# Two transformer layers on eight cores: another order of the same 668 work items

## The chip, the cores and the metric
The kernel runs on the 8 cores of one Trainium2 chip. Each core computes two of the 16 batches, with no exchange between cores. The time is the device time of the slowest core in microseconds (us). A core has TensorE (PE) for matmuls and transposes, VectorE (DVE), ScalarE (ACT) and GpSimd (POOL), and SyncE (SP), which issues nearly all DMAs here. Each works through its own list of instructions in order, and semaphores make one wait for another.

## The reference
For each batch of 512 tokens x 128 features, two layers of the form x + attention(LN(x)) + ffn(LN(x)) are computed, cut here to what matters:

```python
x = L0_attn_x
xn = _layernorm(x, axis=-1)
x = x + _L0_attn_ref(xn, ...) + _L0_ffn_ref(xn, ...)
xn = _layernorm(x, axis=-1)
x = x + _L1_attn_ref(xn, ...) + _L1_ffn_ref(xn, ...)
```

There are three attentions with 16 heads of width 8: a = 0, causal with a distance bias (in `_L0_attn_ref`); a = 1, causal, with rotary keys and queries from a latent (in `_L0_ffn_ref`, which then runs a mixture of 4 experts); a = 2, over all keys, with q and k from a hyperbolic map of x and a tanh network (in `_L1_attn_ref`). `_L1_ffn_ref` is a router that takes 8 of 32 experts and one shared expert.

## The kernel before
The work of a core is cut into 668 items, 334 for each batch. An item is a tuple such as `("st", b, u, g, pair, s)`: kind, batch b, and which part. Each engine's program is one loop `for item in ORDER:` that emits what this engine does for the item and nothing where it has no share. So `ORDER` sets the order on each engine, not a time; items of two engines that share nothing may change places without effect.

The kinds that the prediction speaks of:
- `ln`, `xn`, `zT`, `qk0`, `v0`, `latln`, `latn`, `q1`, `latT`, `k1`, `q1hi`, `k1hi`, `v1`: norms and projections of layer 0. DVE computes the statistics (L1084), the rests of q and k (L1131, L1134) and, for batch 0, the rope products (L1152, L1153); ACT the scaled copies (L869), the copies to bf16 (L917) and half of the copies of the bias table (L430, at `v0` of batch 0 and `q1` of batch 1); POOL the rope of batch 1 and the sums (L1428 to L1430). q and k are stored to DRAM in three bf16 parts and loaded back stacked (`qst`, `kst`) for the scores.
- `mx`: one tile of scores on PE (L595, with bias or mask added by matmuls, L609), whose row maximum DVE takes (L1158). Four to eight form a unit u of eight heads: units 0 and 3 are a = 0, units 1 and 2 are a = 1, units 4 and 5 are a = 2. `mrow` turns a unit's maxima into rows (PE L721, ACT L957, SP L498), which the scores of that unit wait for.
- `st`: a tile of transposed scores (PE L622) and its exponential on ACT (L973) into `probs`, a ring of four. For a = 0 DVE adds the bias in PSUM first (L1175), except for the twelve tiles of batch 0, unit 0 ("late" tiles): ACT copies them out (L969), POOL adds the bias (L1477), ACT exponentiates (L895).
- `pv`: values times probabilities (PE L650). After its last step the result is copied to `oq` (L420 on ACT, L421 on DVE for unit 5), and `fin` transposes it (PE L737) and normalises it (DVE). The next copy to `oq` waits for this `fin`, and the next group's first `pv` waits for the copy.
- `woT`, `wo`: output projections. `moe0` (PE L770, L772; ACT L1006 or DVE L1243) with `down0` (L783), and `moe1` (PE L835, L836; ACT L1056), `glu` (DVE L1339), `comb` (POOL L1502) with `down1` (L846): the experts.
- `ln1`, `xn1`, `hT`, `gate1`, `hid`, `met`, `logm`, `vT`, `qk2`: the chain that makes the inputs of a = 2. `vT` transposes (PE L574), `qk2` multiplies (PE L819, L820), ACT copies the high part of k (L1037), DVE takes the rest (L1314), POOL splits it (L404 to L1389), SP stores and loads; then unit 4's `mx` can start.

PSUM tiles of the paired kinds (`mx`, `st`, `moe0`, `q1`, `k1` and others) go round three double banks in the order of `ORDER`, so PE waits at each for the reader of the tile three before it. The string `TURNS` holds one letter for each turn: c chain, m `mx` and `mrow`, s `st`, p `pv` and `fin`, d `down`; a capital means batch 1. Within a letter the sequence is fixed. The positions of slots, rings and semaphore counts are worked out from `ORDER`.

Of the kernel before, what the change touches and what calls it, by code (L numbers as in the profile page):

```python
# [74 lines left out]
def value_items(u):  # L75
# [16 lines left out]


TURNS = (
    "ccccCcCccCcCCmcmmCcmCmmccmMCmcmMMCmMCMmMCmMCmMMMssMmsmsmmpmsspsMmmMpmspMMMpmMmCMsMMssMmMsMppSSSpSSPS"
    "PsmsPmsmsMmpsmsmSpSpSSPSPpsSPsmmPmspssmPMspSMpmSSpSMMmPSmSPmsMPsMsMspsmsmpSMSPpMmSpSPSSmPsmMPssPMsps"
    "mMsMpMMpSpSMcMSScmmMmPSSPMScMPScmSSPPSScssPPcsspPcssdMCcCpMMpssdcCpdCssdcCMppsscSSpdcSdSpcdCcdcccPPS"
    "ScDCCcDSSSPDCccCcccDCPcDSSPcDSPPCPCCDDCCcCmCcccmCCCdcCCcccccCcccccccddcccmmdCdCmmdcccccmcCcCcmddmmmc"
    "dcccccCccccccdCdmmcmdccccccMMdccCMdMMcdccmCddCMMcCMDDcCCCCCCmCDCMCMCCmCDmmmDCMCCCCmsDDsMDsMspMMCCCCC"
    "CCCmsCpDsMsDsmMpmsmpmsDpsmCspsmspmsCCCCCCCCsMpMDSMpMSSDmSPSCMSPpSMPSmSDSmPSmCCCCCCCCPSPMSMSCPmMSMSMP"  # L100
    "sMPMssDMspsMspsMspssPpMssppssspspSSpSSPSSPSpSPSSPcSPSPSScPSPSDPDPCCC"
)


# [1480 lines left out]
```

## Time and profile before

| What | us |
|---|---|
| median of the three runs | 491.17 |
| lowest, highest run | 490.36, 495.05 |
| the profiled execution | 491.74 |
| its span on the slowest core (6) | 489.8 |
| spans of all cores | 482.5 to 489.8 |
| PE busy on core 6 | 437.6 (89%) |
| DVE, ACT, POOL busy on core 6 | 324.9, 274.3, 155.8 |

The span runs from the first to the last instruction of a core; the device time of that execution is 1.94 us more. Busy shares are means over stages with different limits.

### The profile page before, as it was taken

What the parts mean: (1) busy time and instruction counts of PE and PEld (TensorE: products, weight loads), DVE (VectorE), ACT (ScalarE), POOL (GpSimd) and SP (SyncE); (2) the same over time, 40 slices, a digit from 0 to 9 for tenths busy, and PEclk for the clock granted to TensorE, in tenths of its full rate; (3) what the DMA queues carried; (4) which work ended last, traced back from release to release, by engine and by line L of the source; (5) the groups of instructions that cost most, each with busy time, mean ns of one, the idle gap of its engine ahead of it and who ended that gap; (6) DMA issues with size and microseconds to landing.
All of it is one profiled execution on the core that took longest, in us unless ns stands there. A gap on an engine that the chain in (4) does not pass through costs nothing.

```text
span 489.8 us, 8486 instructions; the slowest of 8 cores (482.5 to 489.8 us)
## 1 busy us (share of the span) xinstructions
PE 437.6 (89%) x3082; PEld 186.3 (38%) x3082; DVE 324.9 (66%) x581; ACT 274.3 (56%) x398; POOL 155.8 (32%) x240
## 2 busy tenths in 40 slices
PE   6688968688989899999999969999999999989992
PEld 5355533423344543443443335334343323222121
DVE  3997685968787875663646358678768676766132
ACT  4752265467887775544254435422222787879972
POOL 4467574422243350200220413574333313030011
PEclk9885555759999999999999998999999999999998
DMA  7766549630513000000000361767162100000000
GB/s 197 262 194 185 140 117 288 228 68 3 104 31 65 4 3 1 2 3 1 0 1 1 129 129 31 206 200 171 23 177 87 55 13 0 3 1 1 3 21 22
DMA packets 30513, 38.81 MB, mean 79 GB/s; under 512 B 3516, under 2 KB 24896, under 8 KB 29568
## 3 DMA queue, kind: packets, MB, share of 16 engines
q1 hardware_dynamic: 29416, 37.76, 27.7%
q10 hardware_dynamic: 1056, 0.52, 0.4%
q8 instruction: 24, 0.39, 0.3%
q14 instruction: 17, 0.14, 0.1%
HBM read 27.98 MB, written 10.09 MB: 78 GB/s over the span
## 4 chain that ended last, share of the span: by engine, by line
PE 44%; issue 6%; DVE 6%; ACT 5%; POOL 3%; DMA 2%; SPq 0%; POOLq 0%; DVEq 0%; ACTq 0%
PE PS L650 7%; PE PS L846 5%; PE PS L835 4%; PE PS L770 4%; PE PS L783 4%; PE PS L622 4%; PE PS L836 4%; DVE nmax L1158 3%; ACT probs L973 3%; PE PS L595 2%; PE PS L579 2%; PE PS L574 1%; PE PS L737 1%; PE PS L804 1%; DMA kst<-scratch_parts 1%
## 5 line engine op out<-in xcount | busy, mean ns | idle before, releaser
L1158 DVE TENSOR_REDUCE nmax<-PS 128x2 f32<-128x1024 f32 (+3 forms) x152 | 171.8, 1163 | 39.3 <-PE PS L609 22.8
L973 ACT ACTIVATE probs<-PS 128x1024 f32<-128x1024 f32 (+1 forms) x148 | 132.8, 945 | 40.0 <-DVE PS L1175 24.2
L595 PE MATMUL PS<-kst,qst 48*128 48x512 bf16 (+3 forms) x384 | 65.7, 364 | 12.4 <-DVE nmax L1158 4.9
L622 PE MATMUL PS<-qst,kst 50*128 50x512 bf16 (+3 forms) x384 | 56.9, 346 | 6.8 <-DVE nmax L1158 4.1
L650 PE MATMUL PS<-probs,vb 128*9 128x512 f32 (+3 forms) x512 | 55.1, 514 | 2.5 <-ACT probs L973 1.5
L1363 POOL TENSOR_TENSOR st<-st,const 128x4 f32<-128x4 f32 x34 | 23.6, 705 | 75.2 <-ACT zb L986 49.1
L1485 POOL TENSOR_SCALAR_AFFINE_SELECT probs<-probs 128x256 f32<-128x256 f32 x64 | 25.3, 409 | 53.0 <-ACT probs L973 52.1
L595 PEld LDWEIGHTS PS<-kst,qst 48*128 48x128 bf16 x384 | 20.1, 99 | 52.7 <-issue 21.2
L1502 POOL TENSOR_TENSOR t<-t,biasT 128x512 f32<-128x512 f32 x22 | 27.8, 1270 | 34.1 <-DVE t L1339 26.1
L622 PEld LDWEIGHTS PS<-qst,kst 50*128 50x128 bf16 x384 | 15.8, 96 | 58.2 <-issue 20.6
L1056 ACT ACTIVATE t<-PS 128x512 f32<-128x512 f32 x24 | 14.3, 597 | 41.7 <-PE PS L836 39.3
L1175 DVE TENSOR_TENSOR PS<-PS,biasT 128x512 f32<-128x512 f32 (+1 forms) x48 | 27.4, 624 | 14.0 <-PE PS L622 13.9
L835 PE MATMUL PS<-zaT,gw 128*128 128x512 f32 x64 | 33.8, 610 | 0.2
L836 PE MATMUL PS<-zaT,uw 128*128 128x512 f32 x64 | 32.7, 592 | 0.0
L650 PE MATMUL PS<-probs,va 128*9 128x512 f32 (+3 forms) x256 | 26.4, 520 | 5.5 <-ACT probs L895 4.2
L770 PE MATMUL PS<-zaT,up 128*128 128x512 f32 x64 | 30.5, 599 | 0.0
L1502 POOL TENSOR_TENSOR rq<-rq,biasT 128x512 f32<-128x512 f32 x10 | 12.7, 1269 | 51.7 <-DVE rq L1339 51.6
L1339 DVE TENSOR_TENSOR t<-t,PS 128x512 f32<-128x512 f32 x24 | 16.4, 686 | 14.1 <-ACT t L1056 13.4
L846 PE MATMUL PS<-t,dw 128*128 128x512 f32 x44 | 23.5, 623 | 0.0
L1477 POOL TENSOR_TENSOR probs<-probs,biasT 128x512 f32<-128x512 f32 (+1 forms) x16 | 17.9, 1133 | 15.1 <-ACT probs L969 15.1
L609 PE MATMUL PS<-identb,biasR 64*128 64x64 bf16 x448 | 19.8, 208 | 0.0
L609 PEld LDWEIGHTS PS<-identb,biasR 64*128 64x128 bf16 x448 | 17.2, 106 | 5.5 <-issue 2.9
(259 smaller groups left out, 633.6 us busy)
## 6 DMA issues: line engine op xcount, KB each, us to landing
biasT<-scratch_weights SPq DMA_DIRECT2D x64, 128.0 KB, 3.4
qst<-scratch_parts SPq DMA_DIRECT2D x24, 192.0 KB, 3.6
kst<-scratch_parts SPq DMA_DIRECT2D x24, 192.0 KB, 4.5
biasT<-in_rel_t SPq DMA_DIRECT2D x2, 1024.0 KB, 10.3
scratch_parts<-q SPq DMA_DIRECT2D x5, 384.0 KB, 4.6
scratch_parts<-k SPq DMA_DIRECT2D x5, 384.0 KB, 2.7
scratch_parts<-q SPq DMA_DIRECT2D x5, 256.0 KB, 4.2
scratch_parts<-k SPq DMA_DIRECT2D x5, 256.0 KB, 2.8
```

What stands on the lines that cost most here:

```text
L595: mm = nc.tensor.matmul(PS[:, place + i, c - keys:c], stack_of(m.qst, i)[:, s, hl // 2, qt * 128:(qt + 1) * 128], stack_of(m.kst, i)[:, s, ...
L609: mm = nc.tensor.matmul(PS[:, place + i, k0:k0 + 64], table, identb[rows, 64 * i:64 * i + 64], start=False, stop=(half == 1 and kt == near ...
L622: mm = nc.tensor.matmul(PS[:, ring + i, c:c + T - q0], stack_of(m.kst, i, ROWS + MAX_PARTS)[:, u % 2, hl // 2, kt * 128:(kt + 1) * 128], s ...
L650: mm = nc.tensor.matmul(PVT[32 * j:32 * j + DH + 1, q0:T], v[:, kt, 8 * hf + 4 * g + j, :], probs[:, tile, j % 2, c:c + T - q0], start=(kt ...
L770: nc.tensor.matmul(PS[:, r + i, :], up0[:, 2 * n + i, :], m.z2T, start=True, stop=False)
L835: nc.tensor.matmul(PS[:, r, :], gw, m.hT, start=True, stop=True)
L836: nc.tensor.matmul(PS[:, r + 1, :], uw, m.hT, start=True, stop=True).then_inc(sem["full"], 1)
L846: nc.tensor.matmul(ACC, lhs, m.hid1[p % HIDDEN], start=(n == HT), stop=(n == HT - 1))\
L973: act.activation(probs[:, n % 4, :, 0:w], PS[:, r:r + 2, 0:w], ACT.Exp, scale=1.0 if a == 0 else RSQ8).then_inc(free, 2)
L1158: dve.tensor_reduce(m.nmax[:, s, qt].rearrange("p (n i) -> p i n", i=2) [:, :, heads[0] // 2:heads[-1] // 2 + 1], PS[:, place:place + 2, 0 ...
L1175: last = dve.tensor_tensor(PS[:, r:r + 2, c:c + w], PS[:, r:r + 2, c:c + w], biasT[:, h:h + 2, 0:w], ALU.add)
L1502: pool.tensor_tensor(hidden, hidden, weights[:, place], ALU.mult).then_inc(e["weighted"], 1)
```

## The change
Only the string `TURNS` differs: which stream gives the next item at each of the 668 turns. Every item, instruction and DMA is still there, once. 327 turns have another letter, and 384 items stand at another place: 230 by one place, 73 by two. The largest move is `down1` of batch 1, tile 14, 24 places earlier. ACT's table loads are 15 in both orders. Two lines of the diff:

```diff
-    "ccccCcCccCcCCmcmmCcmCmmccmMCmcmMMCmMCMmMCmMCmMMMssMmsmsmmpmsspsMmmMpmspMMMpmMmCMsMMssMmMsMppSSSpSSPS"
+    "cccCccCcccCCCcmmCcCmcmmcCmMmcmmCMmMmCMMmCMmmMmCmMMssMsMmMmspsMssMpMsMpmMpmpsCMMMmMssmsmMMMppSSSSpSPS"
...
-    "sMPMssDMspsMspsMspssPpMssppssspspSSpSSPSSPSpSPSSPcSPSPSScPSPSDPDPCCC"
+    "sMPCsMsMspsMspMsspssPpMspspssspspSSSpDSSPSSPSPSpSPcSPSPSScPSPSDPPCCC"
```

Moves in words, beside the three places shown below: `qk0` of batch 0 stands behind `ln` of batch 1 instead of ahead of it. `fin` of batch 1, unit 0, group 0 stands at place 114 instead of 122, where the copy to `oq` that waits for it stands at 119 in both. Near the end, `down1` of batch 1, tile 14 comes at place 637 instead of 661, tile 15 changes places with the last `pv`, and `fin` of batch 0, unit 5, group 1 comes four items later.

First place, PE at the start of layer 0 (about 33 to 40 us). L687 and L688 are `q1` of batch 1, L700 and L701 are `k1` of batch 0; L595 with L609 are maxima of batch 0, unit 0. Before:

```order
L687 MATMUL PS<-zbT,W 128x512
L688 MATMUL PS<-zbT,W 128x512
L595 MATMUL PS<-kst,qst 128x384 x2
L609 MATMUL PS<-identb,biasR 128x64 x8
L595 MATMUL PS<-kst,qst 128x256 x2
L609 MATMUL PS<-identb,biasR 128x64 x8
L595 MATMUL PS<-kst,qst 128x256 x2
L609 MATMUL PS<-identb,biasR 128x64 x8
L700 MATMUL PS<-rk,W1k 128x512
L701 MATMUL PS<-rk,W1k 128x512
```

After, the same engine and place:

```order
L687 MATMUL PS<-zbT,W 128x512
L688 MATMUL PS<-zbT,W 128x512
L595 MATMUL PS<-kst,qst 128x128 x2
L609 MATMUL PS<-identb,biasR 128x64 x4
L595 MATMUL PS<-kst,qst 128x128 x2
L609 MATMUL PS<-identb,biasR 128x64 x4
L595 MATMUL PS<-kst,qst 128x128 x2
L609 MATMUL PS<-identb,biasR 128x64 x4
L595 MATMUL PS<-kst,qst 128x128 x2
L609 MATMUL PS<-identb,biasR 128x64 x4
L700 MATMUL PS<-rk,W1k 128x512
L701 MATMUL PS<-rk,W1k 128x512
```

`k1` now follows `q1` with one paired tile between them (the four 128-wide pieces are one item) instead of two whole tiles between, so it no longer takes the double bank that `q1` used; the maxima of 384 and 256 columns come behind it.

Second place, PE at the first scores (about 59 to 66 us). L622 are the late scores of batch 0, unit 0, L595 with `causal` the maxima of batch 0, unit 1, with `biasR` those of batch 1, unit 0. Before:

```order
L609 MATMUL PS<-identb,biasR 128x64 x8
L595 MATMUL PS<-kst,qst 128x384 x2
L609 MATMUL PS<-identb,biasR 128x64 x8
L595 MATMUL PS<-kst,qst 128x384 x2
L609 MATMUL PS<-identb,biasR 128x64 x8
L622 MATMUL PS<-qst,kst 128x512 x4
L595 MATMUL PS<-kst,qst 128x256 x2
```

After:

```order
L595 MATMUL PS<-kst,qst 128x128 x2
L609 MATMUL PS<-identb,causal 128x64 x4
L595 MATMUL PS<-kst,qst 128x384 x2
L609 MATMUL PS<-identb,causal 128x64 x4
L595 MATMUL PS<-kst,qst 128x384 x2
L609 MATMUL PS<-identb,causal 128x64 x4
L595 MATMUL PS<-kst,qst 128x512 x2
L609 MATMUL PS<-identb,biasR 128x64 x8
L595 MATMUL PS<-kst,qst 128x384 x2
L609 MATMUL PS<-identb,biasR 128x64 x8
L622 MATMUL PS<-qst,kst 128x512 x4
L595 MATMUL PS<-kst,qst 128x384 x2
```

Between `mrow` of batch 0, unit 0 and its first scores stood five maxima; now eight stand there, four of unit 1 having come ahead and one of batch 1 gone behind.

Third place, ACT around `qk2` of batch 0 (about 264 to 277 us). L973 are exponentials of batch 1, unit 3, L1033 is the copy of `vT`, L1037 and L1039 are the high parts of k and q:

```order
 L1033 ACTIVATE zbT0<-PS 128x512
 L973 ACT_TABLE_LOAD
-L973 ACTIVATE probs<-PS 128x1024
-L973 ACTIVATE probs<-PS 128x2x256
+L973 ACTIVATE probs<-PS 128x2x256 x2
 L1037 ACTIVATE k3<-PS 128x512
 L1039 ACTIVATE q3<-rq0 128x512
-L973 ACTIVATE probs<-PS 128x2x256
```

The exponential of 1024 columns that stood between the table load and L1037 has gone twelve places ahead, to before the table changes to the one of L1030, and one of 512 columns has come from behind. On PE the same move puts four matmuls more ahead of `gate1`, one pair of `down0` ahead of `vT`, and its `fin` behind it.

## Rows read from the trace of the kernel before
**Rows 1.** Spans and mean granted clock, the fastest and the slowest core.
```profile
core 0: 482.5 us, clock 0.948
core 6: 489.8 us, clock 0.916
```
**Rows 2.** Page, core 6 in 40 slices of 12.2 us: granted clock in tenths.
```profile
PEclk9885555759999999999999998999999999999998
```
**Rows 3.** Core 6 in windows: width, then PE, PEld, DVE, ACT, POOL busy, clock.
```profile
24.00:60.00 36.00, 31.65 (x304) 19.39 (x305) 28.42 (x50) 14.09 (x24) 23.01 (x25) 0.64 0.61 177
60.00:112.00 52.00, 40.41 (x420) 17.10 (x416) 37.80 (x46) 30.32 (x39) 24.74 (x22) 0.58 0.55 165
300.00:454.00 154.00, 151.05 (x645) 51.77 (x644) 111.54 (x160) 85.16 (x105) 45.61 (x41) 1.00 0.28 77
```
**Rows 4.** Timeline, the first matmuls of moe0, core 0, then core 6.
```profile
177.45 1.99 PE L770 MATMUL PS<-zaT,up 128*128 128x512 f32 x4
```
```profile
184.06 1.98 PE L770 MATMUL PS<-zaT,up 128*128 128x512 f32 x4
```
**Rows 5.** Timeline of core 6 at the start (start, duration; in brackets the idle before).
```profile
15.92 0.86 DVE L1084 BATCH_NORM_STATS2 bst<-xt 128x6 f32<-128x128 f32 x4
...
16.69 2.12 ACT L430 ACTIVATE biasR<-biasT 64x1024 bf16<-64x1024 f32 x2
...
18.06 1.38 DVE L430 CAST biasR<-biasT 64x1024 bf16<-64x1024 f32 x2
...
21.12 1.28 ACT L869 ACTIVATE za<-xn,st 128x128 f32<-128x128 f32 x4 [1.41 <-DVE xn L1093]
```
**Rows 6.** Timeline of core 6, 30 to 50 us.
```profile
38.36 1.48 PE L700 MATMUL PS<-rk,W1k 64*128 64x512 f32 x2 [0.99 <-ACT t L936]
...
43.27 0.61 PE L595 MATMUL PS<-kst,qst 48*128 48x512 bf16 x2 [1.08 <-DMA kst<-scratch_parts]
```
```profile
42.95 1.26 POOL L1430 TENSOR_TENSOR t<-t 128x512 f32<-128x512 f32 x1 [0.83 <-DVE t L1153]
```
**Rows 7.** Timeline of core 6, first scores and maxima, 59 to 85 us.
```profile
59.81 5.22 DVE L1158 TENSOR_REDUCE nmax<-PS 128x2 f32<-128x1024 f32 x5 [2.89 <-PE PS L609]
...
80.99 4.35 DVE L1158 TENSOR_REDUCE nmax<-PS 128x2 f32<-128x1024 f32 x4 [4.41 <-PE PS L609]
```
```profile
67.20 2.49 POOL L1477 TENSOR_TENSOR probs<-probs,biasT 128x512 f32<-128x512 f32 x2
```
**Rows 8.** Timeline of core 6, the first pv behind the late fin.
```profile
122.56 1.04 PE L650 MATMUL PS<-probs,va 128*9 128x512 f32 x8 [0.47 <-ACT oq L420]
```
**Rows 9.** Timeline of core 6, from xn1 to unit 4, batch 0.
```profile
240.03 1.11 DVE L1093 TENSOR_SCALAR xn<-xt,mv,st 128x128 f32<-128x128 f32 x4 [0.23 <-POOL st L1363]
...
245.41 0.66 PE L574 MATMUL PS<-ident,xn 128*128 128x128 f32 x4
...
264.68 0.63 PE L574 MATMUL PS<-ident,zb 128*128 128x128 f32 x4 [0.53 <-DVE zb L1306]
...
269.32 1.02 PE L820 MATMUL PS<-zbT,W 128*128 128x512 f32 x2
269.81 1.51 ACT L973 ACTIVATE probs<-PS 128x1024 f32<-128x1024 f32 x2
...
271.21 0.60 ACT L1037 ACTIVATE k<-PS 128x512 bf16<-128x512 f32 x1
...
288.64 0.39 PE L595 MATMUL PS<-kst,qst 48*128 48x512 bf16 x2 [2.00 <-DMA kst<-scratch_parts]
```
**Rows 10.** Timeline of core 6, the last 36 us.
```profile
454.01 13.22 ACT L973 ACTIVATE probs<-PS 128x1024 f32<-128x1024 f32 x14 [0.23 <-PE PS L622]
...
459.90 1.05 PE L650 MATMUL PS<-probs,vb 128*9 128x512 f32 x8 [0.39 <-DVE oq L421]
...
473.45 1.13 PE L846 MATMUL PS<-t,dw 128*128 128x512 f32 x2
...
475.46 1.05 PE L650 MATMUL PS<-probs,vb 128*9 128x512 f32 x8 [0.88 <-ACT probs L973]
```

More of the change, by code:

```diff
@@ L94 @@
 TURNS = (
-    "ccccCcCccCcCCmcmmCcmCmmccmMCmcmMMCmMCMmMCmMCmMMMssMmsmsmmpmsspsMmmMpmspMMMpmMmCMsMMssMmMsMppSSSpSSPS"
[L96 to L100, printed above, removed]
-    "sMPMssDMspsMspsMspssPpMssppssspspSSpSSPSSPSpSPSSPcSPSPSScPSPSDPDPCCC"
+    "cccCccCcccCCCcmmCcCmcmmcCmMmcmmCMMmMCmMMCmMmmmCmmMMssMsMmmspsMssMpMsMpmMpmpsCMMMmMssmsmMMMppSSSSpSPS"
+    "mPsmPssmMmpsmsPsSpSpSSSpPmsSPmsmPsmpssmPMsSpmSpSSmMMmSPmPMSspMsMPssMpPmsmpsSSpMmSSpMSPSmPsmMPsPsMsps"
+    "mMsMpMMpSSpMMcSScmMmPMSPmScSPMScmSSPPcSSssPPcsspPcsdMCcsCpMdMssdcCpssdCcpCMppsscSSdpcdcdSpCcdccSCPcS"
+    "SPcDCcDSSDPSSCccCcccCDDcPSSPcPDCPCPDCDCCCcmCccmcCCCdCccCccccCccccccdccccdCmdmdmCmcmdccccmcccCmcCmddc"
+    "ccmccccdCcCcdccdmcmmdcccccMcdMcCcMdMMdcccmCCddMMMDccDCCCmCCMCCCCDMCMCDCCmmDmmCCCCCCmsDDsMDsMspMMCCCC"
+    "CCCmsCpDMssDsmpMmsmpsmsDpCmspsmspmsCCCCCCCsMCDpSMSpMSmDSMSPMSPpSMPSmSDCSmPSmCCCCCCCPCSPMSDSMPmSMMPSM"
+    "sMPCsMsMspsMspMsspssPpMspspssspspSSSpDSSPSSPSPSpSPcSPSPSScPSPSDPPCCC"
 )
```

## The prediction
> **What bounds the kernel now.** I read the cores first [rows 1]: the eight spans differ by 7.3 us, and the longer one has the lower clock. Then the slices [rows 2]: PE's clock is at or near its lower level in slices 3 to 8, a little low at slice 24, and full nearly everywhere else. The windows [rows 3] say the same in us. From 300 to 454 us PE is busy 151.05 of 154 us at full clock: 3 us of idle in all, so no order of the same matmuls can gain more than that there, and each item that changes places with its neighbour costs nothing as long as its inputs are ready. From 24 to 112 us PE is idle for 4.35 + 11.6 us and runs at 0.64 and 0.58 of its clock, that is mostly at its lower level, 1.2 GHz instead of 2.4.
>
> Where the spread of the cores arises is told by one milestone, the first expert matmul [rows 4]: 177.45 us on core 0 and 184.06 on core 6, 6.6 of the 7.3 us. From there to the end it is 482.5 - 177.45 = 305.05 and 489.8 - 184.06 = 305.74 us. So behind the milestone every core takes the same time, and ahead of it the clock decides up to 6.6 us. I therefore work out the change in three stretches: up to the milestone, the chain of `qk2`, and the tail.
>
> **The change part by part.** All prices are on core 6, against its span of 489.8 us (491.74 as device time, 0.57 above the median of 491.17); the differences are then taken off the median.
>
> Start: with `qk0` of batch 0 behind `ln` of batch 1, DVE takes the rests of q and k some 2.1 us later (its work for `ln` goes first: from 15.92 to the next step at 18.06 us [rows 5]). DVE itself loses nothing, its sum is the same. ACT waits for them, and its copy of the bias table (2.12 us at 16.69) [rows 5] and the two copies behind it slip by the same 2.1 us. ACT had 1.41 us of idle ahead of the scaled copies of batch 1 at 21.12 [rows 5], so 2.1 - 1.4 = 0.7 us is left, and PE's transposes and everything of batch 1 start 0.7 us later. The store of the last parts hangs on DVE, which is not later, so the stacks of batch 0 come as before. Bounds 0 and +0.8; I take +0.7.
>
> `k1` of batch 0 (first place): PE waited 0.99 us at `k1` for the bank that `q1` of batch 1 had used at 38.36 [rows 6]. In the new order `k1` takes another bank. What follows is DVE's rope product and POOL's sum of k, which waited 0.83 us for it at 42.95 [rows 6]; POOL's own work ahead of it is unchanged, so it gains at most that, and with it go the high part of k, its stores, the loads of unit 1 and `latn` of batch 1. PE then meets the next gate earlier and waits longer: the stack of batch 1, which already cost 1.08 us at 43.27 [rows 6] and lands 0.7 us later by the term above. Behind this gate one maximum more is left to do (that of heads 4 and 5), some 0.8 us at the lower clock. Bounds: the two waits of [rows 6] that can go, 0.83 + 0.99 = 1.8 us gained, against 0.8 lost. I take -0.8, the row of POOL, since POOL's chain is what `latT` of batch 1 waits for.
>
> First scores (second place): DVE's five reductions took 5.22 us [rows 7], so three more put the first late tiles some 3.1 us later. POOL, which adds their bias, was busy until 67.20 us [rows 7] with `k1hi` of batch 1, and the scores lay ready before that, so about 1 us of the 3.1 reaches the late chain. Against it DVE is three reductions ahead, where it later stood idle for 4.41 us at 80.99 [rows 7] because PE was held in order by a `pv` behind that chain; and the new order has one maximum of batch 1 ahead of that `pv`. DVE's idle time from 60 to 112 us is 52 - 37.80 = 14.2 us [rows 3], PE's 11.6, so this stretch is set by the hand-overs and not by a full engine. What the trace does not show is how the late chain and the maxima interlock when they stand otherwise. The end of it is set by two things that came within 1 us of each other, so what one gains the other can withhold. Bounds: three reductions, 3.1 us, either way. I take 0.
>
> `fin` at place 114: in the order before, ACT's copy to `oq` (place 119) waited for a transpose three items further on in PE's list (122), and PE then waited 0.47 us for the copy [rows 8]. Now the transpose lies five items ahead of the copy. Bounds -0.6 and 0; I take -0.5.
>
> `qk2` of batch 0 (third place). PE waited 0.53 us at `vT` for the chain from `logm` [rows 9]; now a pair of `down0` (two matmuls as long as those of `qk2`) stands there, so the wait goes, while 0.3 us of scores (half a tile pair) is added between `vT` and `qk2`. `qk2` is thus done on PE 0.25 us earlier, at 270.1 instead of 269.32 + 1.02 = 270.3. Its reader on ACT came only at 271.21 [rows 9], because the exponentials of 1024 and 512 columns (1.51 us from 269.81) stood first, and these waited for DVE's bias. Now two of 512 columns stand there, one DVE add of three fewer and 0.4 us less on ACT, and they can start earlier, as the scores stand right behind `vT`. So ACT is free when PE is done, and L1037 starts near 270.2: 1.0 us earlier. DVE's rest of k hangs on exactly this copy, POOL on DVE, and then come the stores, the loads and PE's wait of 2.00 us at 288.64. PE arrives there 0.5 to 1.3 us earlier as well, but this gate is the DMA's, so it moves by the 1.0 us of the chain. The cover: DVE now has the bias of one tile and the relu of `moe0` of batch 1 between `y0` and `ln1`, which put `xn1` about 2.5 us later; it was done at 241.1 us and PE took it up at 245.4 without a wait [rows 9], so 1.8 us of slack is left. Behind the gate the norm of batch 1 is queued on DVE behind the first maximum, so the gain is kept. Bounds -1.3 (PE's two waits of this stretch) and 0; I take -1.0.
>
> 300 to 454 us: swaps of neighbours with PE full, 0, at most 1 us either way.
>
> Tail: ACT exponentiates 14 tiles without a break from 454.01 for 13.22 us [rows 10], so it is the bound there and PE has small waits, of which 0.39 us at 459.90. `down1` of tile 14 stood at 473.45, in the shadow of the last exponential (PE waited another 0.88 us for it at 475.46); at that place its 1.1 us cost nothing. Now it stands behind the `pv` at 458 us. It swallows the 0.39 us and pushes PE's list back by 0.7 us. The `fin` that moves four items later gives 0.63 us back to the scores that ACT needs, so ACT does not run dry, but `woT` and the output projection of batch 0 come 0.45 us later and ACT's last four exponentials with them. Tile 15 now lies in the same shadow and lets ACT's copy of the sum go early, which saves 0.2 us at the most. Sum +0.3; bounds -0.2 and +1.0.
>
> The sum: +0.7 - 0.8 + 0 - 0.5 - 1.0 + 0 + 0.3 = -1.3 us. From the median, 491.17 - 1.3 = 489.9 us (from the profiled execution 490.4). The bounds add to -8.0 and +6.7, all at one end at once; a third of that is what I would expect of them together, some 3 us either way.
>
> **The rivals.** One, the low clock ends earlier. The slowest core is one that missed the rise that core 0 had: its first 184 us take 6.6 us longer for the same instructions [rows 4]. If in the new order all cores rise as core 0 did, the slowest comes down by up to that, with the sum to 491.2 - 1.3 - 5 = 485 us. For it: PE's work before the first scores is one denser row of maxima now. Against it: which core rises is decided by chance of the moment, and the slowest of eight counts.
>
> Two, slower: the late chain and the clock. The late scores start 3.1 us later, `mrow` of batch 0, unit 1 now comes two items behind its last maximum instead of nine, so PE waits there for DVE's queue, and each wait keeps the clock down for longer. Price: 3.1 us of the scores in full, 0.7 of the start, and 2 us of clock (a third of 6.6), less 1.5 us for the gains that remain: +4.3, or 495.5 us. It decides when the late chain, not DVE, ends the stretch near 102 us.
>
> The Trainium skill (TensorE: Matmul & The Clock Gate, "HAM oscillation — how this bites in real kernels") warns against idle gaps between bursts of matmuls, since they bring the array back to its lower clock. The trace agrees in that the low clock lies in the windows with 12% and 22% of PE idle, and the full one where PE has 2% [rows 3]. By that rule the longer gaps ahead of the transposes of batch 1 and of the stack's gate speak against this change, and the time would be that of rival two.
>
> Three, the gain of `qk2` is taken by a new wait: if `xn1`'s delay of 2.5 us is more than its slack, `hT`, and with it `vT`, come later, and -1.0 becomes +1: 492 us, inside the forecast's own range.
>
> **How the numbers follow.** The forecast, 489.9 with its own 487 to 493, gets 0.55 with rival three in it; rival one 0.22, centred on 485; rival two 0.23, centred on 495.5. The range to hold 8 in 10 reaches into both, 484.5 to 496.5 us. One per cent, about what a measurement of this kernel can tell from no change, is 4.9 us: faster means below 486.3, slower above 496.1. Most of rival one's half below its middle and a little more make 0.20; of rival two not quite half, and what I may have missed in 327 moves, 0.18; within 1% 0.62.
>
> **What the profile after would show.** Right: the first expert matmul of the slowest core between 181 and 186 us; from it to the end 304 to 305.5 us instead of 305.7; L1037 about 86.2 us behind that matmul instead of 87.15; no wait of L650 for L420 near 122 us; POOL's sum of k at batch 0 without its 0.83 us; DVE's gap of 4.41 us shrunk, with the first L622 some 3 us later. Wrong: the milestone moves by more than 3 us on all cores, or the stretch behind it changes by more than 2 us, which would mean a wait in the PE-bound part that I took for free.

## The result: 503.2 us, 2.3% slower

The changed kernel takes 503.15 us (median of 4 runs, 500.82 to 504.44) against 490.76 us for the kernel before in the same series (489.98 to 495.05): ratio 1.0233, 95% interval 1.0189 to 1.0277. That is 12.4 us slower, on the other side of the forecast and outside its range. All ratios, here and below, are of executions in which no die was slowed by a lower clock than the other's.

The profiled execution took 500.82 us. The cores first, as in [rows 1]: span and mean granted clock.

```profile
core 0: 490.0 us, clock 0.940
core 2: 489.0 us, clock 0.933
core 7: 499.1 us, clock 0.909
```

Every core is longer than the same core before; the fastest core of this kernel is 6.5 us longer than the fastest before (489.0 against 482.5), the slowest 9.3. The slices of the slowest core, core 7, answer to [rows 2], and its windows to [rows 3]: width, then busy time of PE, PEld, DVE, ACT and POOL, then the granted clock.

```profile
PEclk9985555669999989999999987999999999999997
```

```profile
24.00:60.00 36.00, 30.33 (x291) 19.01 (x291) 28.88 (x50) 13.81 (x24) 22.96 (x24) 0.64 0.61 177
60.00:112.00 52.00, 40.57 (x418) 18.18 (x419) 37.86 (x46) 30.71 (x40) 25.12 (x22) 0.57 0.57 165
300.00:454.00 154.00, 150.07 (x593) 52.23 (x592) 111.14 (x163) 79.47 (x100) 48.76 (x50) 0.98 0.27 77
182.50:187.00 4.50, 4.23 (x22) 1.37 (x22) 1.23 (x5) 2.26 (x4) 1.53 (x4) 0.62 0.01 4
```

The first two windows hardly moved. The fourth is new: in slice 15 of the row above, an 8 stands where [rows 2] has a 9, and the window shows why. The clock lies at 0.62 there, mostly at its lower level of 1.2 GHz, though PE is busy for 4.23 of 4.50 us. The milestone of [rows 4]:

```profile
189.16 1.98 PE L770 MATMUL PS<-zaT,up 128*128 128x512 f32 x4
```

It is at 189.16 us, and 499.1 - 189.16 = 309.9 us follow it, where 305.7 followed before. So both stretches grew, the first by 5.1 us and the second by 4.2. Over all eight cores the milestone is 5.6 us later (median).

**Where it was lost.** The two orders hold the same items, and at many places the sets of items ahead are equal. At such places I took the start of the same item on PE in both traces. The table gives the delay that each stretch of places adds (median of the eight cores, us); "spells" counts the cores on which the clock fell to 1.2 GHz near 133 to 138 us and near 175 to 184 us (two single cores of the last kernel had one more, at 150 and at 316 us).

```
places        0-91  92-141 142-160 161-185 186-240 241-303 304-337 338-364 365-377 378-540 541-633 634-667  spells
changed        2.7   -0.3     0.9     1.1     1.5     1.0    -1.1     2.0     1.6     0.5     1.2     0.5    0, 6
0-91 new       0.2   -1.2     0.0     0.0     0.0     0.0     0.0     0.2     0.1     0.0     0.0     0.0    0, 0
92-250 new    -1.1    0.7     2.3     1.1     1.5    -0.1     0.0     1.0     0.0     0.0     0.0     0.0    8, 8
from 92 new   -1.4    0.8     2.3     1.1     1.4     1.0    -1.1     2.7     1.9     0.5     1.2     0.5    8, 6
```

A stretch whose order is the old one shows what chance does. Two stretches are left to it: up to place 91, and from 338 to 364, where the clock is at its lower level for 0 to 13.7 us, differently on each core and in each execution. With the old order there, the medians of the kernels below lie between -1.9 and +2.6 us up to place 91, and between -0.3 and +1.8 us from 338 to 364, so the 2.7 and the 2.0 of the changed kernel can hardly be told from chance. Elsewhere, where order and spells are the same, the entries repeat from kernel to kernel to 0.1 us, and they are what the experiments take apart. The medians of a row do not add up where the cores differ: those of the changed kernel sum to 11.6 us, and its median core is 7.6 us longer in this execution.

### The profile page after: what moved, and what is told of

It is laid out like the page before. It is cut to its first block, busy times and chain, and to the rows that moved or that the text cites. A ratio compares the mean times of both kernels' runs of the same rounds, so it can differ in the third digit from the quotient of the medians.

```text
span 499.1 us, 8486 instructions; the slowest of 8 cores (489.0 to 499.1 us)
## 1 busy us (share of the span) xinstructions
PE 441.3 (88%) x3082; PEld 187.2 (38%) x3082; DVE 324.1 (65%) x581; ACT 274.2 (55%) x398; POOL 155.4 (31%) x240
## 4 chain that ended last, share of the span: by engine, by line
PE 41%; ACT 3%; DMA 3%; DVE 3%; issue 2%; POOL 2%; SPq 1%; POOLq 0%; ACTq 0%; DVEq 0%
PE PS L650 6%; PE PS L846 6%; PE PS L835 5%; PE PS L836 5%; PE PS L783 3%; PE PS L622 3%; PE PS L770 3%; PE PS L595 3%; ACT probs L973 2%; PE PS L579 1%; PE PS L804 1%; PE PS L737 1%; DVE nmax L1158 1%; DMA kst<-scratch_parts 1%; PE PS L574 1%
## 5 line engine op out<-in xcount | busy, mean ns | idle before, releaser
L973 ACT ACTIVATE probs<-PS 128x1024 f32<-128x1024 f32 (+1 forms) x148 | 132.8, 944 | 47.2 <-DVE PS L1175 23.9
L595 PE MATMUL PS<-kst,qst 48*128 48x512 bf16 (+3 forms) x384 | 66.9, 368 | 14.5 <-DMA kst<-scratch_parts 5.0
L622 PE MATMUL PS<-qst,kst 50*128 50x512 bf16 (+3 forms) x384 | 56.6, 343 | 9.7 <-DVE nmax L1158 4.5
L595 PEld LDWEIGHTS PS<-kst,qst 48*128 48x128 bf16 x384 | 19.9, 99 | 56.3 <-issue 20.3
L622 PEld LDWEIGHTS PS<-qst,kst 50*128 50x128 bf16 x384 | 15.8, 95 | 62.2 <-issue 20.4
L835 PE MATMUL PS<-zaT,gw 128*128 128x512 f32 x64 | 34.0, 613 | 0.2
L1477 POOL TENSOR_TENSOR probs<-probs,biasT 128x512 f32<-128x512 f32 (+1 forms) x16 | 17.8, 1132 | 13.9 <-ACT probs L969 13.7
L609 PE MATMUL PS<-identb,biasR 64*128 64x64 bf16 x448 | 19.5, 211 | 0.0
L609 PEld LDWEIGHTS PS<-identb,biasR 64*128 64x128 bf16 x448 | 17.4, 109 | 4.9 <-issue 2.2
```

What stands on the lines that cost most here:

```text
L595: mm = nc.tensor.matmul(PS[:, place + i, c - keys:c], stack_of(m.qst, i)[:, s, hl // 2, qt * 128:(qt + 1) * 128], stack_of(m.kst, i)[:, s, ...
L609: mm = nc.tensor.matmul(PS[:, place + i, k0:k0 + 64], table, identb[rows, 64 * i:64 * i + 64], start=False, stop=(half == 1 and kt == near ...
L622: mm = nc.tensor.matmul(PS[:, ring + i, c:c + T - q0], stack_of(m.kst, i, ROWS + MAX_PARTS)[:, u % 2, hl // 2, kt * 128:(kt + 1) * 128], s ...
L835: nc.tensor.matmul(PS[:, r, :], gw, m.hT, start=True, stop=True)
L973: act.activation(probs[:, n % 4, :, 0:w], PS[:, r:r + 2, 0:w], ACT.Exp, scale=1.0 if a == 0 else RSQ8).then_inc(free, 2)
```

## Experiments

All kernels are the kernel before with parts of the new order. Where the sets of items ahead are equal, the strings of the two orders can be cut and joined, and nothing else changes. Each diff shows the cut; `OLD` and `NEW` are the two strings. Ratios are to the kernel before, run beside it, with 95% intervals. Each trace is one execution of its kernel.

**The head of the order alone.**

```diff
-TURNS = OLD
+TURNS = NEW[:92] + OLD[92:]
```

> The new order up to place 92 (until the first scores of batch 1, some 95 us), the old one behind it. Theory A, small waits everywhere: the new order costs a little in each stretch, and this one has its share alone: the first expert matmul comes 2.5 to 3 us later (median of the cores), the stretch behind it keeps 305 us, time 493 to 494.5 us. Theory B, the early clock: nearly the whole loss of 12 us comes from the first 95 us, because the cores that rose early no longer do: time 498 us or more. Theory C, the loss is behind place 92 alone and the head is neutral: 490 to 492 us.

Measured: 491.27 us, ratio 1.0011 (0.9990 to 1.0031). Theory C. Neither the clock's chance nor the late chain cost anything that can be measured. In the trace, place 89 came 2.1 us late and place 106 was 1.1 us early: the three maxima that stand ahead of the first scores are paid and given back. Between places 92 and 106 every core gained 0.9 to 1.2 us; how much of the rest is order and how much chance, one trace does not tell.

**Everything behind it.**

```diff
-TURNS = OLD
+TURNS = OLD[:92] + NEW[92:]
```

> The old order up to place 92, the new one behind it; the complement of the kernel with the new head. Theory A: the waits of the later stretches remain, about 2.5 us from 95 to 180 us, 1.5 us from 290 to 400 us and 2 us in the last 100 us: 496 to 499 us, and this loss and that of the new head add up to the full 12 us. Theory B: 490 to 492.5 us. Theory C: 500 to 503 us.

Measured: 502.37 us, ratio 1.0239 (1.0196 to 1.0283): the whole loss. Theory C again.

**Places 92 to 250, and the stretch of `qk2`.**

```diff
-TURNS = OLD
+TURNS = OLD[:92] + NEW[92:251] + OLD[251:]
```

> The new order from place 92 to 250 alone (some 95 to 245 us), the old one ahead of it and behind. Theory A: five new waits of PE of 0.4 to 1.8 us each (scores of batch 1, unit 0 and unit 1 waiting for ACT or DVE) stay, the place 251 is reached 2.5 to 3 us later on all cores and nothing behind gives it back: 493 to 494.5 us. Theory B: these waits are absorbed by the next wait or are a consequence of the shifted head, and place 251 moves by less than 1 us: 490 to 492 us.

Measured: ratio 1.0158 (1.0106 to 1.0210), some 7.8 us, two thirds of the loss and more than either theory gave. From place 92 to 251 PE lost 5.4 us (5.2 to 6.9 by core), but its idle time had grown by 3.2 us only. The rest is the clock. Core 1 before, in three windows, and then core 1 of this kernel in four:

```profile
120.00:132.60 12.60, 11.66 (x152) 5.17 (x150) 9.48 (x13) 10.31 (x14) 3.80 (x10) 1.00 0.60 127
132.00:136.00 4.00, 3.65 (x66) 1.81 (x68) 3.77 (x8) 3.27 (x5) 2.08 (x6) 1.00 0.13 26
176.00:180.00 4.00, 3.95 (x44) 1.75 (x48) 1.95 (x6) 2.96 (x4) 2.30 (x6) 1.00 0.01 4
```

```profile
120.00:132.60 12.60, 10.08 (x158) 4.59 (x151) 9.62 (x14) 9.92 (x14) 5.01 (x13) 1.00 0.63 127
132.60:136.00 3.40, 3.39 (x30) 0.93 (x30) 2.17 (x2) 0.70 (x2) 0.48 (x2) 0.50 0.03 10
136.00:176.60 40.60, 36.08 (x568) 17.86 (x562) 32.44 (x42) 29.43 (x48) 16.47 (x39) 1.00 0.10 22
176.60:180.00 3.40, 3.27 (x24) 1.44 (x24) 1.58 (x9) 2.53 (x3) 1.28 (x4) 0.55 0.01 5
```

In two spells of 3.4 us PE does 30 and 24 matmuls, where before it did 66 and 44 in 4 us. It looks fully busy in them, so the busy share hides the loss and the clock column shows it. Ahead of the first spell PE was busy for 80% of 12.6 us, in pieces (93% before): none of its waits there is longer than 0.8 us.

```diff
-TURNS = OLD
+TURNS = OLD[:251] + NEW[251:342] + OLD[342:]
```

> The new order from place 251 to 341 alone (some 245 to 290 us), which holds the chain of qk2 of batch 0 that the prediction took to gain 1.0 us. Theory A, the prediction's own step: with the old head the gain appears, L1037 starts 86.2 us behind the first expert matmul instead of 87.15 and the time is 489.3 to 490.3 us. Theory B, rival three of the prediction: the pair of down0 ahead of vT and the delay of xn1 take the gain, L1037 stays at 87 us or later and the time is 490.5 to 492 us.

Measured: 490.67 us, ratio 0.9997 (0.9967 to 1.0027). Theory B as a result, by another way than either theory said. The two waits at `vT` and at the `pv` behind `qk2` (0.53 and 0.81 us) did go, and the table's -1.1 from 304 to 337 is there. But from 251 to 303 the same order costs 1.0 us, and L1037 on core 6 came at 271.89:

```profile
271.89 0.60 ACT L1037 ACTIVATE k<-PS 128x512 bf16<-128x512 f32 x1
```

That is 87.7 us behind its milestone of 184.19, not 86.2. Of the 1.0 us, 0.4 is a new wait of PE at `mrow` of batch 1, unit 3; the rest lies in busy PE, and what it is stays open. The 1.0 us lost and the 1.1 us gained cancel on every core.

**What brings the spells.** Four kernels with parts of the middle, and two that join parts.

```diff
-TURNS = OLD
+TURNS = OLD[:142] + NEW[142:161] + OLD[161:]
```

> The new order from place 142 to 160 alone (some 125 to 134 us). In the kernel with the new order from 92 to 250, PE lost 2.3 us here on every core: 0.7 us of it is idle time, the rest a spell of 1.2 GHz from 132.6 to 136 us that the kernel before does not have. Theory A, the items of this stretch bring the spell by themselves: the same 2.2 to 2.4 us are lost, place 161 and the end come that much later, 493 us. Theory B, the clock falls because of the longer waits ahead of it (0.56 us at 121, 0.37 at 126, 0.71 at 116 us), which are not here: the clock stays at 2.4 GHz, the loss is 0.5 to 0.9 us and the time 491 to 491.8 us.

```diff
-TURNS = OLD
+TURNS = OLD[:220] + NEW[220:251] + OLD[251:]
```

> The new order from place 220 to 250 alone (some 164 to 182 us), in which the second such spell lies (176.6 to 180 us, PE at 1.2 GHz through mrow of batch 0, unit 3 and the scores and pv behind it). Theory A, the items of this stretch bring it: 1.6 us lost from place 235 to 241, on six or more cores, time 492 to 493 us. Theory B, it is brought by what lies ahead of it: only the wait of 0.45 us at place 241 stays and the time is 490.8 to 491.5 us.

```diff
-TURNS = OLD
+TURNS = OLD[:92] + NEW[92:142] + OLD[142:]
```

> The new order from place 92 to 141 alone (some 96 to 125 us), the stretch ahead of the one that lost 2.3 us. In the kernel with the new order from 92 to 250 it moved place 141 by +0.6 us only. Theory A, this stretch's waits (1.08 us at place 95, 0.71 at 122, 0.56 at 131) make the clock fall near 133 us: a spell of 1.2 GHz of 3.4 us appears there on most cores, though the items from 142 on are the old ones, and 2 us or more are lost: 492.5 to 493.5 us. Theory B, the fall needs these waits and those from 142 on together: no spell on at least seven cores, +0.6 us, 491 to 492 us.

```diff
-TURNS = OLD
+TURNS = OLD[:161] + NEW[161:220] + OLD[220:]
```

> The new order from place 161 to 219 alone (some 134 to 164 us). Theory A, its waits are its own: PE idles 0.37 us twice and 0.74 us at places 176, 177 and 181, place 186 is reached 1.2 us later (0.35 gained ahead of it, 1.5 lost behind 168) and about 1 us is left at place 235; time 491.5 to 492.5 us, and the spell of 1.2 GHz near 178 us stays away. Theory B, the spell near 178 us hangs on these waits: it appears on most cores and the loss at place 241 is over 2 us, 493 us or more. Theory C, they came from the items ahead of 161: place 186 moves by less than 0.5 us and the time is 490.5 to 491 us.

Measured, in this order: ratios 1.0032 (0.9993 to 1.0072), 1.0052 (1.0007 to 1.0097), 1.0031 (1.0009 to 1.0053) and 1.0042 (1.0010 to 1.0073). The traces say more than these. Places 142 to 160 cost 0.95 us on seven cores, with the clock at 2.4 GHz (theory B), and 2.64 us on core 6, which alone had the spell (theory A); so one spell is worth 1.7 us there. Core 6 of that kernel in the two windows:

```profile
134.00:137.40 3.40, 3.40 (x34) 0.96 (x37) 2.04 (x2) 0.60 (x1) 0.18 (x2) 0.51 0.04 10
178.00:181.40 3.40, 3.18 (x17) 0.77 (x17) 0.80 (x4) 2.06 (x4) 1.53 (x4) 0.57 0.01 5
```

Places 220 to 250 cost 0.5 us in the trace, as theory B has it, with a spell near 176 us on two cores; the ratio (2.6 us) is above what that theory gave. Places 92 to 141 cost 0.67 us and bring no spell on any core (theory B). Places 161 to 219 cost 1.4 us by place 241, nearly all of it between 168 and 186, and bring none either (theory A, with its waits where it said). Core 1 of that last kernel, PE's waits in this stretch:

```profile
143.63 0.39 PE L622 MATMUL PS<-qst,kst 50*128 50x512 bf16 x2 [0.36 <-DVE nmax L1158]
144.39 0.62 PE L650 MATMUL PS<-probs,vb 128*9 128x256 f32 x8 [0.37 <-POOL probs L1485]
146.78 0.39 PE L622 MATMUL PS<-qst,kst 50*128 50x384 bf16 x4 [0.73 <-DVE nmax L1158]
```

The scores wait for a reduction that has nothing to do with them: they need the bank that a maximum held, and in the new order the maximum ahead of them was issued later. DVE had idled for 1.93 us just before, since PE had not given it its tile. That is what a swap of neighbours does when the banks are shared.

Two things limit these four readings. The traced executions of the kernels with places 220 to 250 and 161 to 219 (490.52 and 489.89 us) are the fastest of their kernels, so others may have had more spells. And the four ratios add up to 1.57%, the 1.58% of the whole middle: that the parts bring spells together which they do not bring alone is seen in the traces and not in the times.

```diff
-TURNS = OLD
+TURNS = OLD[:92] + NEW[92:161] + OLD[161:]
```

> The new order from place 92 to 160: the two stretches of which each alone left the clock at 2.4 GHz near 133 us (the first on all eight cores, the second on seven). Theory A, the two together bring the spell: 1.2 GHz for some 3.4 us near 133 us on six or more cores and 2.9 us lost at place 161 against place 92; time 493 to 494.5 us. Theory B, it hangs on what comes behind too, or on chance: a spell on two cores at most and the sum of both runs, 0.6 + 0.95 = 1.5 us; 491.5 to 492.5 us.

Measured: ratio 1.0075 (1.0050 to 1.0100), 494.1 us. Theory A: the two stretches of which one alone brought no spell and the other one on a single core bring it together on seven cores, and place 161 is 3.0 us late (1.2 on core 0, which had none). And more: the same seven cores had the second spell, near 177 to 183 us, where the items stand in the old order, and lost another 1.5 us to it. Core 1 has both, core 0 neither, the latter in windows that lie 5 us later, as its work does:

```profile
120.00:133.00 13.00, 10.47 (x162) 4.70 (x154) 10.03 (x14) 10.32 (x14) 5.04 (x13) 1.00 0.58 123
133.00:136.40 3.40, 3.12 (x22) 0.76 (x24) 2.16 (x2) 0.41 (x2) 0.46 (x2) 0.50 0.03 10
136.40:176.90 40.50, 37.11 (x578) 18.63 (x576) 33.09 (x45) 30.28 (x49) 16.93 (x40) 1.00 0.10 22
176.90:180.30 3.40, 3.13 (x20) 0.86 (x14) 1.08 (x6) 2.37 (x3) 1.53 (x4) 0.57 0.01 5
```

```profile
125.00:138.00 13.00, 10.52 (x162) 4.70 (x155) 10.03 (x14) 10.31 (x14) 4.99 (x13) 1.00 0.62 123
138.00:141.40 3.40, 3.37 (x54) 1.31 (x54) 3.35 (x3) 0.89 (x2) 0.92 (x3) 1.00 0.03 10
178.00:187.00 9.00, 8.39 (x74) 3.88 (x72) 5.17 (x14) 6.69 (x10) 2.71 (x8) 1.00 0.01 4
```

```diff
-TURNS = OLD
+TURNS = OLD[:161] + NEW[161:251] + OLD[251:]
```

> The new order from place 161 to 250, the complement within the middle. Its first part alone lost 1.2 us of waits with no spell of 1.2 GHz, its second alone 0.5 us and a spell near 176 us on two cores. Theory A, they need each other: the spell near 177 us is there on six or more cores and place 250 is reached 2.6 to 3 us later; 493 to 494.5 us. Theory B, it needs the stretches ahead of 161: a spell on two cores at most, +1.7 us, 492 to 493 us.

Measured: ratio 1.0060 (1.0026 to 1.0093). Theory B: no spell on any core, +1.8 us at place 250.

So the first spell appears only in kernels with the new order of places 142 to 160, behind many short waits and no long one. But waits are not all that decides. In the kernel with places 92 to 160, PE was busy for 10.52 us on core 0 and 10.47 on core 1 of the 13 us shown ahead of the moment, and only core 1 had the spell. The changed kernel has all of the new order, idles more between places 92 and 161 than the two kernels that have the new order of places 92 to 250 behind the old head (6.0 to 6.6 us against 5.4 to 5.7, on cores 0, 1 and 6; 3.6 before), and has no first spell on any core. What the traces show beside the waits is when the items come, counted from the clock's last rise to 2.4 GHz, near 106 us. Five traces have the new order from 142 to 160, with 40 cores. The end of `fin` of batch 1, unit 0, group 1 (place 139) lies 20.06 to 20.61 us behind that rise on the 24 cores with the spell. On the 16 without, it lies at 19.82 to 20.11 us (seven cores of the kernel with places 142 to 160 alone) or at 20.65 to 24.96 us (core 0 of the kernel with places 92 to 160, and all eight of the changed kernel). So a part that is harmless by itself, as the head or places 92 to 141, can bring a spell or keep it away by shifting the work. This is read from the traces; no run shifts the work alone to test it.

In the two kernels that have a first spell over an old order behind place 161 (places 92 to 160, and core 6 of places 142 to 160), each core with the first also had the second, and no other core did. Either the first spell brings the second, by the shift that it makes, or both have one cause; the runs do not part the two.

A spell costs 1.2 to 1.8 us: 1.7 on core 6 above, 1.8 and 1.5 for the first and the second in the kernel with places 92 to 160, and 1.2 for the second in the kernel with everything behind place 92 new, where the six cores with it lose 1.7 us from place 230 to 241 and the two without it 0.5. The Trainium skill (TensorE: Matmul & The Clock Gate, "A second HAM failure mode: psum-queue depth-cycling") describes a like case: frequent short idles between groups of matmuls let the clock go up and down. The traces agree in that spells follow on short waits, and differ in that the kernel with the most of them has no first spell.

**The back of the order, and one pair of neighbours.**

```diff
-TURNS = OLD
+TURNS = OLD[:342] + NEW[342:]
```

> The new order from place 342 to the end (from some 285 us). Theory A, small waits of their own: 1.5 to 2 us between places 365 and 377 (down1 of batch 0, tile 0 ahead of the last factor of the combination, so that PE waits for DVE), 0.5 us from 541 to 571, 1.4 us from 588 to 664 and 0.2 us at a few places between: +4 us, 494 to 495.5 us. Theory B, PE is full there and catches up, as the prediction had it: 490.5 to 492 us.

Measured: ratio 1.0075 (1.0046 to 1.0103), 3.7 us. Theory A: 1.9 us at 365 to 377, 0.5 to 540, 1.2 to 633 and 0.5 in the tail, 4.1 in all. The largest piece was then split in two.

```diff
-(down1 0,16) (combT 0) (met 1) (route 1) (moe1 0,0)
+(down1 0,16) (met 1) (combT 0) (route 1) (moe1 0,0)
```

> The order before with two pairs of neighbours swapped: met of batch 1 ahead of combT of batch 0, and moe1 of batch 0, tile 0 ahead of route of batch 1 (which PE has no share in). Theory A, combT heads a long chain (copy by ACT, sum and division by DVE, store, load of the rows, POOL's products) and every wait of met goes on top: POOL's first product and with it the first down1 come 0.6 us or more later against moe1 of batch 0, tile 0, and PE waits for it: +0.3 to +1.0 us at place 377. Theory B, as the prediction had it, neighbours with ready inputs cost nothing: 0 at place 377. Time in both cases 490.5 to 492 us; the place in the trace decides.

The kernel that ran swaps `combT` and `met` alone; `moe1` and `route` stayed. Measured: 493.04 us, ratio 1.0049 (1.0033 to 1.0065), and 1.9 us lost at place 377 (median; 1.2 to 2.3 on seven cores, 4.7 on core 0, whose clock also fell for 3.4 us right behind the wait). Theory A, and twice the size it gave. One swap of neighbours, both with PE full around them, is slower by half a per cent. Core 5 before, from `combT` to the first two `down1` of the routed experts, by engine:

```profile
297.18 0.60 PE L829 MATMUL PS<-ident,za 128*32 128x128 f32 x4
298.13 1.10 PE L810 MATMUL PS<-rq,W 128*128 128x512 f32 x2 [0.35 <-DVE nmax L1158]
299.93 1.02 PE L835 MATMUL PS<-zaT,gw 128*128 128x512 f32 x2
...
306.79 1.02 PE L846 MATMUL PS<-t,dw 128*128 128x512 f32 x2
307.65 1.02 PE L846 MATMUL PS<-rq,dw 128*128 128x512 f32 x2
...
297.87 0.59 ACT L1047 ACTIVATE rk<-PS 32x512 f32<-32x512 f32 x1 [0.25 <-issue]
...
298.48 0.31 SPq L524 DMA_DIRECT2D scratch_weights<-rk  x1
...
304.57 1.27 POOL L1502 TENSOR_TENSOR t<-t,biasT 128x512 f32<-128x512 f32 x1 [5.40 <-DVE t L1339]
```

The same core with the pair swapped:

```profile
294.63 1.12 PE L810 MATMUL PS<-rq,W 128*128 128x512 f32 x2 [0.50 <-ACT t L1024]
...
296.45 0.60 PE L829 MATMUL PS<-ident,za 128*32 128x128 f32 x4
296.88 1.02 PE L835 MATMUL PS<-zaT,gw 128*128 128x512 f32 x2
...
305.20 1.12 PE L846 MATMUL PS<-t,dw 128*128 128x512 f32 x2 [1.28 <-POOL t L1502]
306.76 1.13 PE L846 MATMUL PS<-rq,dw 128*128 128x512 f32 x2 [0.44 <-POOL rq L1502]
...
297.29 0.57 ACT L1047 ACTIVATE rk<-PS 32x512 f32<-32x512 f32 x1
...
297.89 0.31 SPq L524 DMA_DIRECT2D scratch_weights<-rk  x1
...
303.88 1.26 POOL L1502 TENSOR_TENSOR t<-t,biasT 128x512 f32<-128x512 f32 x1 [10.37 <-DMA biasT<-scratch_weights]
```

Read both from the first L835, the experts' first matmul. Before, the transpose of the weights L829 starts 2.8 us ahead of it, the store 1.5 us ahead, and POOL has the rows before it has the data (it waits for DVE). Swapped, the transpose is 0.4 us ahead and the store 1.0 us behind; POOL waits for the load until 7.0 us behind L835 (4.6 before), and PE for POOL, 1.28 + 0.44 us. The moved item is 0.6 us long and was never late itself; behind it hangs a chain of copy, store, load and product whose slack (the time by which a result is ready before it is needed) was less than the 2.3 us that it moved.

```diff
-TURNS = OLD
+TURNS = OLD[:366] + NEW[366:378] + OLD[378:]
```

> The order before with places 366 to 377 in the new order alone: down1 of batch 0, tile 0 ahead of comb of tile 3, tile 1 three items later, vT of batch 1 three earlier. Theory A, the wait is made here: place 378 is reached 0.7 to 1.5 us later. Theory B, it is made by the pair combT and met ahead of it, which delays the rows: 0 to 0.3 us here, and the sum of both runs falls short of the 1.9 us of the new order from place 342, since the gap of the two only opens together.

Measured: 490.25 us, ratio 0.9987 (0.9957 to 1.0016); place 377 moved by 0.1 us. Theory B: the 12 items at which PE is seen to wait are innocent, and the pair 14 places ahead of them carries it all.

**Joining gains, and mending the new order.**

```diff
-TURNS = OLD
+TURNS = NEW[:92] + OLD[92:304] + NEW[304:340] + OLD[340:]
```

> The new order in the two stretches where it gained in the traces, up to place 92 (PE 1.1 us earlier at place 106, median of the cores) and from 304 to 339 (1.0 us earlier: the two waits around vT and qk2 of batch 0 go), the old one elsewhere. Theory A, gains add up like losses: 2 us, 488.5 to 489.5 us. Theory B, the wait of PE for the stacks of unit 4 (2.0 us at 288.64) takes the second gain and the clock's chance the first: 490.3 to 491.5 us.

Measured: ratio 1.0022 (0.9992 to 1.0051). Theory B. The 1.0 us from 304 to 337 is in the trace, but the median core had lost 1.8 us again by place 364. That stretch has PE's wait for the stacks of unit 4 and also 1 to 3 us of chance, so theory B's reason for it is not shown. The kernel does not beat the one before.

```diff
-TURNS = NEW
+TURNS = NEW[:142] + OLD[142:161] + NEW[161:168] + OLD[168:186] + NEW[186:351] + OLD[351:354] + NEW[354:]
```

> The changed kernel with three short stretches put back to the old order: places 142 to 160, 168 to 185 and the pair of combT and met at 352 and 353, 39 of 668 places. Theory A, the loss of 12 us is made at few places: 0.95 + 1.5 us of waits, 1.9 us behind combT and the two spells (2.4 us) go: 495.5 to 497.5 us. Theory B, other waits of the new order take their place: 499 to 502 us.

Measured: 496.47 us, ratio 1.0133 (1.0079 to 1.0187). Theory A: 39 of 668 places, put back, bring the ratio from 1.0233 to 1.0133, 4.9 us, or 6.7 us by the medians of the two series. The spell near 180 us is left on one core of eight. Core 7, which had it in the changed kernel, is at full clock:

```profile
131.00:137.00 6.00, 5.54 (x91) 2.73 (x89) 5.68 (x9) 5.38 (x7) 2.34 (x6) 1.00 0.49 122
175.00:184.00 9.00, 8.06 (x74) 3.88 (x72) 5.45 (x14) 6.60 (x9) 2.99 (x8) 1.00 0.01 4
```

## Why the prediction was wrong

The step that failed is the choice of places: "each item that changes places with its neighbour costs nothing as long as its inputs are ready", and with it the term "300 to 454 us: swaps of neighbours with PE full, 0". I worked out six places closely and gave the other moves nothing. The stretches by ratio: head +0.1%, middle +1.6%, `qk2` 0.0%, back +0.75%, together 2.4% against the 2.3% measured. Point by point, in the order of the prediction:

- **"Behind the milestone every core takes the same time."** The prediction read this from cores 0 and 6. On all eight cores of that trace the rest differs by 2.9 us, since the clock is at its lower level for 0 to 6.8 us between 286 and 299 us. So chance had a second place, which the sum did not see.
- **Start, +0.7.** Right in kind. Core 7 of the changed kernel, the first two rows below: ACT's bias copy is 2.3 us later than in [rows 5] and the scaled copies 0.9 us, where 2.1 and 0.7 were forecast.
- **`k1` of batch 0, -0.8.** POOL's sum of k follows without its wait of [rows 6] (third row), and PE waits 2.82 us at the stack instead of 1.08 (fourth). With the +0.7 of the start, the net at place 36 was +0.5 us in the kernel with the new head (median; -1.4 to +1.7 by core), inside the bounds; whether `k1` gained 0.8 of it can't be told from so wide a spread.
- **First scores, 0 (3.1 either way).** Right in sum, not in a step. DVE's eight maxima take 8.34 us in one piece (fifth row; 5.22 in [rows 7]), POOL starts the bias 2.4 us later (last row) where the prediction let 1 us reach the late chain, and all of it came back by place 106.

```profile
19.00 2.12 ACT L430 ACTIVATE biasR<-biasT 64x1024 bf16<-64x1024 f32 x2
...
22.04 1.28 ACT L869 ACTIVATE za<-xn,st 128x128 f32<-128x128 f32 x4
...
43.01 1.26 POOL L1430 TENSOR_TENSOR t<-t 128x512 f32<-128x512 f32 x1
...
43.72 0.61 PE L595 MATMUL PS<-kst,qst 48*128 48x512 bf16 x2 [2.82 <-DMA kst<-scratch_parts]
...
61.25 8.34 DVE L1158 TENSOR_REDUCE nmax<-PS 128x2 f32<-128x1024 f32 x8 [2.75 <-PE PS L609]
...
69.57 2.50 POOL L1477 TENSOR_TENSOR probs<-probs,biasT 128x512 f32<-128x512 f32 x2 [0.89 <-ACT probs L969]
```

- **`fin` at place 114, -0.5.** The wait named in [rows 8] is gone (second row below: no bracket), but PE waits 0.71 us just ahead of it and 0.56 us behind, for exponentials that stand a place further on. Places 92 to 141 cost 0.67 us instead of gaining 0.5, outside the bounds of -0.6 and 0: where one wait went, others came close by, which I had not looked for. That these are the whole 0.67 us is not shown.

```profile
122.64 0.28 PE L622 MATMUL PS<-qst,kst 50*128 50x256 bf16 x2 [0.71 <-ACT probs L973]
...
123.71 1.05 PE L650 MATMUL PS<-probs,va 128*9 128x512 f32 x8
...
127.91 0.39 PE L595 MATMUL PS<-kst,qst 48*128 48x512 bf16 x2 [0.56 <-ACT probs L973]
```

- **`qk2`, -1.0.** Measured 0. L1037 stands 87.6 us behind the milestone on core 7 (276.75 - 189.16, the row below), where 86.2 was forecast and 87.15 was there before. PE's two waits went as said; the price ahead of `vT` was put at nothing and is 1.0 us. In result, rival three; but not through `xn1`, whose reader `hT` of batch 0 shows no wait.

```profile
276.75 0.60 ACT L1037 ACTIVATE k<-PS 128x512 bf16<-128x512 f32 x1
```

- **Places 142 to 250 (125 to 182 us): no term at all.** Here lie 3.5 us of waits and clock in the changed kernel and 4.9 in the one that keeps the old head, the largest loss.
- **300 to 454 us, 0 (1 either way).** Measured 3.6 us with the old head (1.9 + 0.5 + 1.2), of which 1.9 comes from one pair at 300 us and is lost at 309 us. The argument that PE has 3 us of idle in all bounds what can be gained; it says nothing of what can be lost. That PE is full showed that all its inputs came in time, not by how much.
- **Tail, +0.3.** Measured +0.5, inside its bounds. The new wait is that of `fin` for DVE behind the last `pv`, the row below.

```profile
487.05 0.66 PE L737 MATMUL PS<-ident,oq 128*128 128x128 f32 x4 [0.93 <-DVE oq L421]
```

Rival two had the right side and the wrong place: its stretch, the late chain, costs nothing (ratio 1.0011). Its second half, that waits let the clock fall, is what happened, only 40 to 80 us later, and as a part of the loss: the larger part is waits.

What stays open: the new order of places 92 to 250 costs 5.4 us in the trace and 7.8 us by the ratio (1.58%), whose interval, 5.2 to 10.3 us, holds both. What brings the clock down at one moment and not at another is known only as far as said above. The single swaps behind the 0.95 us at 142 to 160, the 1.5 us at 168 to 185 and the 1.2 us at 541 to 633 were not tried one by one.

## What to carry to other kernels

Where an engine is full, an order can gain only its idle time, but it can lose much more: every input that is in time there has a slack, and a move of one place is free only if that is more than the move. So for each moved item follow what hangs on it to the end of its chain, through copies, stores and loads, and not to its next reader; where the wait shows is not where it is made (14 places apart here). And look at short waits together: with several under 1 us each the clock went down for 3.4 us, which cost up to 1.8 us more. Whether it does depends on the moment too, so compare several cores and executions before a spell is laid to an item.

## What the runs showed of the hardware

A spell of 1.2 GHz of 3.4 us costs 1.2 to 1.8 us and hides in a busy PE (3.39 of 3.40 us busy, 0.50 granted clock). It can come on all eight cores at the same place, in a stretch where PE is 80% busy and its longest wait is under 0.8 us. It can also stay away from all eight over the same items with more waits: on the 24 cores with it, the item at place 139 ended 20.06 to 20.61 us behind the clock's last rise, on the 16 without it 19.82 to 20.11 or 20.65 to 24.96 us. Of the 24 cores in four kernels that had one near 133 us, 22 had a second near 177 us, eight of them in kernels whose order there is the old one; the other eight cores of those two kernels had neither. In the changed kernel and in the one with places 220 to 250 it came without a first.
